# Feed-forward values through ScalarE and POOL, with reordered first tiles and a written-out end

**Profiler page.** One profiled execution on the slowest core, in us unless ns is written; L12 is line 12 of the kernel. 1 busy time (PEld: TensorE's weight loads), 2 busy tenths in 40 slices (PEclk: granted clock), 3 DMA queues, 4 the chain that ended last, 5 costly groups with the idle time before them and its releaser, 6 DMA issues.

```text
span 1875.1 us, 48824 instructions
## 1 busy us (share of the span) xinstructions
PE 1737.4 (93%) x19865; PEld 997.8 (53%) x19866; DVE 1703.3 (91%) x1775; ACT 1327.6 (71%) x2363; POOL 1203.0 (64%) x892
## 2 busy tenths in 40 slices
PE   8999997688999999999999999999999999999886
PEld 2233322355656565556565655565656556655553
DVE  6788976899999999999999999999999999999954
ACT  0465665577778778777887787778877887778742
POOL 3011114799687767876877787769776787777721
PEclk8699999799999999999999999999999999999899
DMA  5121201000101010110011000110101010001001
GB/s 163 53 60 54 62 27 38 7 10 17 44 16 41 16 27 13 45 43 17 10 27 47 24 31 15 28 44 16 42 17 28 12 48 16 16 9 29 12 12 28
DMA packets 61702, 59.12 MB, mean 32 GB/s; under 512 B 12928, under 2 KB 52096, under 8 KB 61488
## 3 DMA queue, kind: packets, MB, share of 16 engines
q1 hardware_dynamic: 61488, 56.09, 10.5%
HBM read 32.80 MB, written 4.39 MB: 20 GB/s over the span
## 4 chain that ended last, share of the span: by engine, by line
PE 52%; DVE 35%; issue 8%; ACT 3%; DMA 1%; SPq 0%; POOL 0%; DVEq 0%; POOLq 0%; ACTq 0%
PE ps_o L1190 9%; PE ps_g L1134 7%; PE ps_g L1178 7%; DVE rot L1484 6%; DVE ss L1462 6%; PE ps_s L1165 5%; DVE rcos L1470 4%; PE ps_g L1220 4%; DVE ss_max L1440 3%; PE ps_f L1230 3%; PE ps_g L1143 3%; DVE PT L1456 3%; PE ps_s L367 3%; DVE den L1448 3%; PE ps_o L384 3%
## 5 line engine op out<-in xcount | busy, mean ns | idle before, releaser
L1020 POOL TENSOR_TENSOR rsin<-qk,scaled_tab 128x1024 f32<-128x1024 f32 x192 | 455.5, 2394 | 26.0 <-issue 26.0
L1134 PE MATMUL ps_g<-wqk,xs 128*128 128x512 f32 x768 | 404.1, 609 | 10.5 <-ACT qk L1308 5.4
L1190 PE MATMUL ps_o<-zT,M 128*128 128x256 f32 x1536 | 350.6, 382 | 0.0
L1353 ACT COPY zT<-ps_g 128x512 f32<-128x512 f32 x384 | 196.6, 598 | 208.2 <-PE ps_g L1178 208.2
L1190 PEld LDWEIGHTS ps_o<-zT,M 128*128 128x128 f32 x1536 | 291.6, 191 | 72.8 <-issue 35.6
L1143 PEld LDWEIGHTS ps_g<-ident,rot 128*128 128x128 f32 x1536 | 191.2, 142 | 232.1 <-issue 147.4
L1044 POOL TENSOR_TENSOR Pl<-Pl,rden_l 128x1024 f32<-128x1024 f32 x96 | 184.5, 1922 | 167.5 <-DVE rcos L1477 153.3
L1308 ACT COPY qk<-ps_g 128x512 f32<-128x512 f32 x376 | 223.1, 594 | 67.0 <-PE ps_g L1134 55.5
L1143 PE MATMUL ps_g<-ident,rot 128*128 128x128 f32 x1536 | 232.4, 275 | 27.1 <-ACT xnT L1366 24.7
L1470 DVE TENSOR_TENSOR rcos<-qk,scaled_tab 128x2048 f32<-128x2048 f32 x96 | 225.8, 2352 | 10.2 <-DVE rot L1484 0.5
L1477 DVE TENSOR_TENSOR rcos<-rcos,rsin 128x2048 f32<-128x2048 f32 x96 | 221.8, 2310 | 9.9
(11 more groups left out here) (141 smaller groups left out, 2723.4 us busy)
## 6 DMA issues: line engine op xcount, KB each, us to landing
wqk<-in_wqk SPq DMA_DIRECT2D x24, 256.0 KB, 4.4
xs<-xF SPq DMA_DIRECT2D x168, 32.0 KB, 1.9
Q<-q_parts SPq DMA_DIRECT2D x48, 96.0 KB
K<-k_parts SPq DMA_DIRECT2D x48, 96.0 KB
xw<-xw SPq DMA_DIRECT2D x96, 48.0 KB, 1.9
wvT<-in_wvT SPq DMA_DIRECT2D x6, 512.0 KB, 4.3
wo<-in_wo SPq DMA_DIRECT2D x6, 512.0 KB, 5.1
scaled_tab<-in_tab SPq DMA_DIRECT2D x24, 128.0 KB
```

Source lines behind the costliest of these rows:

```text
L1020: nc.gpsimd.tensor_tensor(r4[:, :, :, e, :], n4[:, :, :, 1 - e, :], sin[:, :, :, e, :].broadcast_to([128, 2, H, DH // 2]), ALU.mult).then_ ...
L1134: nc.tensor.matmul(bank_g("qk", T, j)[:], xs[:, it % 2, W + 128 * t:W + 128 * t + 128], wqk[:, S * j:S * j + S], start=True, stop=True).th ...
L1190: last = nc.tensor.matmul(ps_o[:, 0:256], M[(it // B) % 2][:, h, :], zT[:, h, 256 * half:256 * half + 256], start=h == 0, stop=h == H - 1)
L1353: nc.scalar.copy(zT[:, :, q0:q0 + W], full_g("z", T, w)[:].rearrange("p (h q) -> p h q", h=H)).then_inc(g_free, 1)
```

**Timings so far.**

| what | value |
|---|---|
| time, median of 3 (lowest to highest) | 1878.55 us (1876.88 to 1880.65) |
| profiled execution: time, span | 1876.92 us, 1875.1 us |
| TensorE busy, weight loads | 93%, 53% |
| VectorE busy | 91% |
| ScalarE busy | 71% |
| POOL busy | 64% |
| first scores of the local layers begin on TensorE | 342.9 us |
| maxima of tile 0 begin on VectorE | 344.99 us |
| maxima of the last tile begin on VectorE | 1811.60 us |
| VectorE busy in 250 to 300 us | 25.29 us |
| chain that ended last | TensorE 52%, VectorE 35%, issue 8%, ScalarE 3% |

**Task.**

```python
def ffn_layer(x, g, bln, W1, b1, W2, b2):
    mu = x.mean(-1, keepdims=True)
    var = ((x - mu) ** 2).mean(-1, keepdims=True)
    xn = (x - mu) / jnp.sqrt(var + 1e-05) * g + bln
    hg = xn @ W1 + b1
    a, gate = jnp.split(hg, 2, -1)
    return a * jax.nn.gelu(gate, approximate=False) @ W2 + b2
...
x1 = _layernorm(x + dense_attention(x))
y = x1
for i in range(DEPTH):                      # 6
    y = attn_layer(shift_tokens(y), Wqkv[i], q_scale[i], k_scale[i], Wo[i]) + y
    y = ffn_layer(shift_tokens(y), ln_g[i], ln_b[i], W1[i], b1[i], W2[i], b2[i]) + y
...
return _layernorm(x1 + y)
```

**Modification.** Three parts in one diff.

1. In the value slot ScalarE evicts each chunk of values from `ps_f` with its bias into `xn`, and POOL multiplies it with the gate in `hid`. VectorE's `hidden` is left only for the last two sequence-layers. Chunk k waits in ScalarE for POOL's product of chunk k-1, since all chunks use the same place in `xn`.
2. The first tiles: queries and keys of tiles 0 and 1 are projected one group of the dense attention sooner, their squares are made on VectorE, and tile 0's products and slots -2 to 0 are interleaved earlier with the dense attention's end. The two `rot` buffers are placed apart.
3. The slots from 96 on are replaced by a `drain` in each engine. It normalises the last tile ahead of the layer norm, makes the last shifted copies on ScalarE instead of by DMA, uses the banks `ps_f` and `ps_o` in turn, and handles the last output, norm and store in halves.

```diff
 (POOL)
+            def times_gate(it, k):
+                m = FC[k]
+                pool.wait_ge(f_free, fi["hidden", it, k] + 1)
+                pool.wait_ge(g_free, gi["gate", it, k] + 1)
+                nc.gpsimd.tensor_tensor(hid[0:m, k, :], xn[:].rearrange("p t d -> p (t d)")[0:m, :], hid[0:m, k, :], ALU.mult).then_inc(gated, 1)
             def slot(T):
+                values = ffn_at("value", T)
                 if is_tile(T + 2):
                     inverse_norms(T + 2)
                 if is_tile(T - 1):
                     normalise(T - 1)
+                if values is not None:
+                    times_gate(values, 0)
                 if is_tile(T + 3):
                     sin_part(T + 3)
                     guard_norms(T + 3)
+                if values is not None:
+                    times_gate(values, 1)
+                    times_gate(values, 2)
...
 (ScalarE)
+            def take_value(it, k):
+                m = FC[k]
+                act.wait_ge(f_full, fi["hidden", it, k] + 1)
+                if k:
+                    act.wait_ge(gated, 3 * it + k)
+                nc.scalar.activation(xn[:].rearrange("p t d -> p (t d)")[0:m, :], ps_f[0:m, :], ACT.Identity, bias=cols[0:m, 3 + k:4 + k]).then_inc(f_free, 1)
...
                     if is_tile(T + 1):
                         take_qkT(T + 1, j)
+                    if j == 0 and values is not None:
+                        take_value(values, 0)
...
                 if is_tile(T + 3):
                     first_guess(T + 3)
+                if values is not None:
+                    take_value(values, 1)
                 if is_tile(T + AHEAD):
                     squares(T + AHEAD)
+                if values is not None:
+                    take_value(values, 2)
-                if is_tile(T - 1) and T < NTILE:
+                if is_tile(T - 1):
                     for w in range(4):
                         take_z(T - 1, w)
...
 (VectorE, slot)
-                if values is not None:
-                    hidden(values, 0)
...
-                if values is not None:
-                    hidden(values, 1)
...
-                if values is not None:
-                    hidden(values, 2)
...
 (TensorE, ffn_out)
+                if it == SECOND:
+                    pe.wait_ge(f_free, fi["hidden", it, 2] + 1)
+                else:
+                    pe.wait_ge(gated, 3 * (it + 1))
...
 (TensorE, end of the dense attention)
+                    local.slot(-2)
                     output_copied = transpose_output()
-                    local.slot(-2)
+                    local.slot(-1)
                     project_output(output_copied, bank_m(), m_full)
-                    local.slot(-1)
+                    pe.wait_ge(a_free, ua.now() + 2)
+                    local.slot(0)
+                    transpose_last_y()
...
 (TensorE)
+            def drain():
+                attention_out(LAST, 0, 1)
+                weigh_inputs(NTILE - 1)
+                last_transposes(0)
+                ffn_norm(SECOND)
+                last_attention()
+                last_transposes(1)
+                for k in range(3):
+                    ffn_gate(SECOND, k)
+                ffn_in(LAST)
+                for k in range(3):
+                    ffn_values(SECOND, k)
+                ffn_out(SECOND)
+                ffn_norm(LAST)
+                last_transposes(2)
+                for k in range(3):
+                    ffn_gate(LAST, k)
+                for k in range(3):
+                    ffn_values(LAST, k)
+                for half in range(2):
+                    last_out(half)
+                for half in range(2):
+                    last_transposes(3 + half)
```

More of the change, by code:

```diff
@@ L415, in transpose_y, with transpose_last_y @@
                 last.then_inc(a_full, 1)
+            def transpose_last_y():
+                pe.wait_ge(s_y, NT * B)
+                ps = bank_m()
+                for t in range(NT):
+                    last = nc.tensor.transpose(ps[:, 128 * t:128 * t + 128], y[:, t, :], keep.ident[:])
+                last.then_inc(s_yT, 1)
             pe.wait_ge(s_ident, 16)
@@ L773, in bank_uses @@
                 use(g, "z", T - 1, w)
+    for w in range(4):
+        use(g, "z", NTILE - 1, w)
+    use(o, "attn", LAST, 1)
+    for it in (SECOND, LAST):
+        use(g, "xn", it)
+        for k in range(3):
+            use(g, "gate", it, k)
+            use((f, o, f)[k], "hidden", it, k)
+        use(o, "out", it)
+    use(f, "out", LAST)
     return g, o, f
@@ L856, in local_layers @@
         x = keep.xF
-        SLOT_B = range(0, SLOTS[-1] + 1)
+        SLOT_B = range(0, NTILE)
         def tile_at(T):
@@ L981, in sync @@
                         load(layer, n)
[L983 to L987, removed]
+            for b, tiles in FINAL:
+                first, behind = tiles[0], tiles[-1] + 1
+                sp.wait_ge(c_norm, behind)
+                rows = slice(128 * (first - NT * b), 128 * (behind - NT * b))
+                sp.dma_start(out[b, rows].rearrange("(t p) d -> p t d", p=128), y_fin[:, first:behind, :]).then_inc(c_out, 16)
+            sp.wait_ge(c_out, 16 * len(FINAL))
         def gpsimd(pool):
@@ L1079, in gpsimd @@
                 slot(T)
+            normalise(NTILE - 1)
+            rstd_of(SECOND)
+            last_rstd(0)
+            last_rstd(1)
+            rstd_of(LAST)
+            for i in range(2, len(FINAL)):
+                last_rstd(i)
         def tensor(pe):
@@ L1233, in last_transposes, with last_out @@
[L1233 to L1239, removed]
+                last.then_inc(o_full if it == SECOND else f_full, 1)
+            def last_out(half):
+                ps = (bank_o, bank_f)[half]("out", LAST)
+                pe.wait_ge(f_free, fi["hidden", LAST, 2] + 1)
+                for k, m in enumerate(FC):
+                    last = nc.tensor.matmul(ps[:, 0:256], w2[0:m, k, :], hid[0:m, k, 256 * half:256 * half + 256],
+                                            start=k == 0, stop=k == len(FC) - 1)
+                last.then_inc((o_full, f_full)[half], 1)
@@ new lines, in last_attention @@
+            def last_attention():
+                for t in (2, 3):
+                    pe.wait_ge(g_free, gi["z", NT * LAST + t, 3] + 1)
+                    if t == 2:
+                        bank_o("attn", LAST, 1)
+                    for h in range(H):
+                        last = nc.tensor.matmul(ps_o[:, 128 * (t - 2):128 * (t - 2) + 128], M[(LAST // B) % 2][:, h, :],
+                                                zT[:, h, 128 * t:128 * t + 128], start=h == 0, stop=h == H - 1)
+                last.then_inc(o_full, 1)
@@ new lines, in last_transposes @@
+            def last_transposes(i):
+                b, tiles = FINAL[i]
+                if i < 2:
+                    pe.wait_ge(f_free, fi["out", NIT - B + b] + 1)
+                elif i == 2:
+                    pe.wait_ge(o_free, oi["out", SECOND] + 1)
+                else:
+                    pe.wait_ge((o_free, f_free)[i - 3], (oi, fi)[i - 3]["out", LAST] + 1)
+                if i == 0:
+                    pe.wait_ge(sub_done, NTILE)
+                elif i < 4:
+                    pe.wait_ge(c_sum, i)
+                else:
+                    pe.wait_ge(l_free, 1)
+                for t in tiles:
+                    c = 128 * (t - tiles[0])
+                    last = nc.tensor.transpose(keep.ps_2[:, i // 4, c:c + 128], x[:, 128 * t:128 * t + 128], ident[:])
@@ L1375, in slot @@
                     norm(gates)
-                if T == NTILE:
-                    for w in range(4):
-                        take_z(T - 1, w)
+                values = ffn_at("value", T)
                 for j in range(4):
@@ L1400, in slot, with shift_last, drain @@
                     first_guess(T + 3)
+                if values is not None:
+                    take_value(values, 1)
                 if is_tile(T + AHEAD):
                     squares(T + AHEAD)
-                if is_tile(T - 1) and T < NTILE:
+                if values is not None:
+                    take_value(values, 2)
+                if is_tile(T - 1):
                     for w in range(4):
                         take_z(T - 1, w)
+            def take_value(it, k):
[4 more added lines that the diff above has]
+                nc.scalar.activation(xn[:].rearrange("p t d -> p (t d)")[0:m, :], ps_f[0:m, :], ACT.Identity, bias=cols[0:m, 3 + k:4 + k]).then_inc(f_free, 1)
+            def shift_last(half):
+                act.wait_ge(o_free, oi["attn", LAST, half] + 1)
+                if half == 0:
+                    act.wait_ge(f_full, fi["ln", SECOND] + 1)
+                c, base = 256 * half, (LAST % B) * S + 256 * half
+                skip = 1 - half
+                nc.scalar.copy(xs2[0:64, c:c + 256], x[0:64, base:base + 256]).then_inc(last_xs2, 1)
```

(82 more changed lines are left out.)

172 lines of the change are left out of this document (87 added, 85 removed).

**Estimate beforehand.** VectorE was taken to set the pace in steady tiles, TensorE close behind. 1878.5 + 42 (sequences) - 28 (start and end) = 1892 us, lowered to 1888 because collisions may partly fall into waits; range 1840 to 1928 us.

**After the run.** The kernel after takes 1989.58 us (median of 5 runs, 1987.7 to 1990.93) against 1877.12 us for the kernel before on the same chip (1876.07 to 1880.65): ratio 1.06, 95% interval 1.0583 to 1.0617. It is slower by 112 us. The prediction was 1888 us with a range of 1840 to 1928 us.

A forecast was written before the change was run, and what follows sets the result against it.

The forecast's parts named there:

- the wait at the end of the chain: Value tile, TensorE: third value matmul, which waited 0.65 us, now waits for ScalarE's eviction behind guess, guard and sines.
- Who sets the pace: Steady tiles: VectorE sets the pace, busy 97.30 of 100 us; TensorE follows closely at 95.34 us.
- The collision: Value tile: delayed sines collide with VectorE, 1 to 2.3 us; other two gate products meet cosine and sum, about 1 us each.
- The net per sequence: Four steady tiles: slower by +2 us per sequence, +42 us over 21 sequences (from +1 to +4).
- The start: First tiles: VectorE's tile 0 work moves where it is half idle, first scores some 17 us sooner; 15 us gained.
- The end: From the last tile's maxima at 1811.60 to the run's end at 1875.1: 13 us taken off.
- three parts of the 13 us: Last tile: softmax first, two banks, and halves, together 13 us off.
- the 28 forecast: Start and end together: 28 us subtracted in the sum.
- The forecast's case on the other side: Collisions cost only what leaves VectorE, tile period stays, ends alone give 1850 us; chance of faster 0.38.

**Why the prediction was wrong.**

The forecast was 1888 us (1840 to 1928); measured were 1989.58 against 1877.12 us. The direction was right and the mechanism was named, but two terms of the sum were wrong: the wait at the end of the chain, and the gain at the start.

**The main cause.** In one tile of each sequence of four, the value tile, POOL multiplies the first value chunk with the gates just ahead of the sines of a later tile. That pushes the sines under VectorE's rotation. Both engines then lose time, and two small operations of that tile come late: POOL's guard, 0.32 us of work on the sums of squares, and ScalarE's guess, the first estimate of the inverse norms, which needs it. ScalarE works in program order and so holds everything behind the guess, the eviction that TensorE waits for first of all; TensorE then makes the scores late, and VectorE idled 5.04 us for them. With that one product moved behind the guard, and all else kept, the kernel took 1890.74 instead of 1989.58 us. With the values multiplied on VectorE again it took 1869.05 us. So about 120 us belong to the value part, and about 99 of them to the place of one instruction of 1.28 us per sequence. With the product behind the guard four of 21 value tiles still took 18 to 21 us: exactly those in which the guard started 0.14 to 0.20 us behind the rotation instead of ahead of it.

**Who sets the pace: right.** The forecast said that VectorE sets the pace with TensorE close behind. The tiles behind made up for nothing: of four, the two without any part of this still took 15.2 and 15.6 us, as before.

**The collision: right for the sines, not for the other products.** Forecast were 1 to 2.3 us for the sines, and about 1 us for each of the other two gate products, which were to meet the cosine product and the sum. The sines took 6.70 instead of 4.69 us, VectorE's cosine product 4.20 instead of 2.29. The other two products came so late, at 1106.57 and 1109.59 us in a value tile that starts at 1091.39 us, that the cosine product was over and the sum took its usual 2.29 us. So VectorE's own work was about even: 2.0 us left it, 1.9 came back.

**The net per sequence: the failed step.** The forecast "put the net at +2 us per sequence, +42 us over 21 sequences (from +1 to +4)". Measured are 68.51 against 62.39 us, so +6.1, and +126.2 us over the stretch. The forecast named the chain (guard behind the sines, guess behind the guard, eviction behind the guess, third value matmul behind the eviction), but priced it at nothing: its collisions, 1 to 2.3 us and 2 us, less the 2.0 us that leave VectorE, already give 1 to 2.3 us. TensorE's wait in front of that matmul, 0.65 us before, was 4.40 us, and it lay on the path: attention output and values stand ahead of the weighing and the next scores, for which VectorE then idled 5.04 us. What the parts are worth, by runs (the parts need not add up):
- Leaving the collision and taking the work that TensorE needs out from behind the guess brought four tiles from 68.51 to 65.27 us (1930.37 us in all). The queue behind the guess is thus worth 3.2 us per sequence. The other 2.9 us are the collision, POOL's lateness and whatever the new order itself costs; no run parts them.
- Filling TensorE's wait with 10 matmuls of no use brought four tiles to 66.74 us (1962.46 us in all), though it added work. So 1.8 of these 3.2 us were no wait but the clock: behind 4.4 us without work it was granted at 0.54, and the 16 weighing matmuls took 3.61 us; with the wait filled it was 1.00 and they took 2.00. The forecast had no term for this.
- Moving the second eviction alone ahead of the guess gave only 6.5 us of the 112 (1983.07 us): the copies of z, the weighed inputs, stand behind the guess as well and took its place, with a wait of 3.80 us on TensorE and a clock of 0.50 behind it.

**The start: wrong, 15 us forecast, nothing gained.** The forecast reasoned that the first scores come some 17 us sooner. They come 15 us sooner, at 327.94 instead of 342.90 us, but VectorE takes their maxima at 345.10 us, as before at 344.99. Six more kernels with the same first tiles did so at 344.83 to 350.28 us in their profiled executions. The timeline of the kernel after, first tiles:

```profile
307.13 8.79 POOL L1046 TENSOR_TENSOR rsin<-qk,scaled_tab 128x1024 f32<-128x1024 f32 x2 [4.58 <-DVE rcos L1618]
...
318.45 0.23 ACT L1412 ACTIVATE ln_ss<-sm 128x32 f32<-128x32 f32 x1 [9.94 <-POOL sm L1053]
...
320.65 0.57 ACT L543 COPY oT_a<-ps_s 128x512 f32<-128x512 f32 x1
...
327.63 0.69 DVE L631 TENSOR_TENSOR y<-ps_f,x_r 128x512 f32<-128x512 f32 x1 [9.39 <-PE ps_f L409]
...
333.02 4.39 DVE L1625 TENSOR_TENSOR rot<-rcos,rn 128x2048 f32<-128x2048 f32 x1
...
337.55 4.21 DVE L1611 TENSOR_TENSOR rcos<-qk,scaled_tab 128x2048 f32<-128x2048 f32 x1
```

The same two places in the kernel before:

```profile
322.55 0.68 DVE L620 TENSOR_TENSOR y<-ps_f,x_r 128x512 f32<-128x512 f32 x1
...
344.99 1.22 DVE L1440 TENSOR_REDUCE ss_max<-ps_s 128x16 f32<-128x1024 f32 x1 [4.91 <-PE ps_s L1165]
```

It is the same pattern: sines and VectorE's products collide (8.79 us), ScalarE waits 9.94 us in front of a guess with the copy of the dense attention's output behind it, and VectorE waits 9.39 us for the projection of that output, which it takes at 327.63 instead of 322.55 us. From there to the maxima it has the same work as before. So the 5.1 us that it is late there use up the 4.91 us that it had waited for the first scores: these had been worth at most 4.91 us, not 15. That the queue in front of the guess is the reason of the late projection is read from the trace; no run tested it.

**The end: right in sum.** 13 us were forecast, 13.1 us came (50.4 instead of 63.5 us from the last maxima); in the six other kernels with this end it took 50.4 to 52.2 us, so 11.3 to 13.1 us came. The forecast named three parts of the 13 us without a price for each, so that the sum fits says nothing of the parts. Together, with the values back on VectorE, first tiles and end brought 0.6% or some 11 us of the 28 forecast.

**The sum with the measured terms:** 1878.5 + 126.2 + 0.1 - 13.1 = 1991.7 us, against 1989.58 measured. These terms are parts of the measured span, so that they add up proves no cause; the runs above do. The forecast's case on the other side (collisions cost only what leaves VectorE, 1850 us) was right about the collisions: 1.9 of 2.0 us came back here, and 1.7 with the product moved behind the guard (3.14 and 3.17 us instead of 2.29 twice). It left out the queue behind the guess, and its ends were worth some 11 us, not 28.

**What to carry to other kernels.**

Work that is moved to POOL also moves everything behind it on POOL: before placing it, look which of VectorE's products on SBUF run at that time, and put it where VectorE reads PSUM or reduces. A margin matters: here 0.15 us between the start of a small POOL operation and that of VectorE's product decided over 2.4 to 5.2 us of a tile. Then follow each result of POOL to the engine that stands in front of it: an in-order engine that waits for a small late operation (here a guard of 0.32 us) holds back all that others need from it, and taking one instruction out of that queue can only put the next one there, as here. A wait on TensorE such as the 4.4 and 3.8 us here has to be priced with the slower clock behind it.

**What the runs showed of the hardware.**

- When POOL and VectorE both had products with two inputs on SBUF, they took turns by whole instructions: VectorE's 2.29 us product showed 4.20 us, ending 2.1 us after the sines had ended, and the two halves of the sines took 6.70 instead of 4.69 us, with VectorE's rotation of 2.34 us undisturbed between them. The section "Key points" of the "GPSIMD Engine Reference" in the Trainium skill names this contention for VectorE instructions with two SBUF inputs; the trace agrees. It hits POOL's small one-input operations as well: the guard of 128x32 took 2.24 instead of 0.32 us. With the first product moved behind it, it took 0.32 us in the 17 value tiles in which it started 0.14 us or more ahead of VectorE's rotation, and 2.24 to 2.27 us in the four in which it started as little behind. While VectorE read scores from PSUM or reduced, POOL's product of 128x1024 took its usual 1.90 us.
- POOL's undisturbed product of 128x512 took 1.28 us here and that of 85x512 1.26 us (0.74 us on VectorE), where the forecast had 1.16 us from the nearest row.
- Behind 4.4 us of wait on TensorE 16 matmuls took 1.6 us more, at a granted clock of 0.54. Ten useless matmuls in the wait made the kernel 27 us faster than it was (1962.46 against 1989.58 us).
- A float32 matmul of 128x256 on a full array took 0.43 us when issued 18 times in a row (7.8 us up to the next instruction): each shows as two entries (x36) of 0.22 us.
